# Another order of the four engines' calls in the prologue of a fused attention and mixture-of-experts block

**Trace summary.** How to read it: one execution, slowest core, us unless ns; L and a number is a source line. 1 busy time by engine, 2 the same in 40 slices (tenths; PEclk the granted TensorE clock), 3 DMA queues, 4 the chain that set the end, 5 groups by cost and what they waited for, 6 DMA issues and landing times.

```text
span 491.7 us, 11482 instructions
## 1 busy us (share of the span) xinstructions
PE 463.1 (94%) x3921; PEld 393.0 (80%) x3921; DVE 364.3 (74%) x707; ACT 307.7 (63%) x877; POOL 184.0 (37%) x220
## 2 busy tenths in 40 slices
PE   6968989999999988899999999999999999999994
PEld 6856777877777766678898888989898988889893
DVE  4757577745965598786878878788787887887873
ACT  1667767766776676633666767565665756666661
POOL 7154523742366248454322224322242223321121
PEclk9997999999999999999999999999999999999999
DMA  8720121320033016906578786868866797778661
GB/s 229 191 69 18 34 53 35 99 87 19 2 102 86 19 46 186 228 7 201 137 218 245 225 285 193 262 202 273 243 223 224 218 281 228 242 225 253 181 188 34
DMA packets 60184, 77.37 MB, mean 157 GB/s; under 512 B 6450, under 2 KB 41872, under 8 KB 60144
## 3 DMA queue, kind: packets, MB, share of 16 engines
q1 hardware_dynamic: 54320, 66.92, 46.3%
q0 software_dynamic: 5824, 9.93, 6.9%
HBM read 67.49 MB, written 10.21 MB: 158 GB/s over the span
## 4 chain that ended last, share of the span: by engine, by line
PE 59%; DVE 13%; issue 11%; ACT 7%; POOL 5%; DMA 4%; SPq 0%; DVEq 0%; ACTq 0%; POOLq 0%
PE bank L1888 9%; PE bank L1890 8%; PE bank L1889 8%; PE gate_banks L2556 8%; PE up_banks L2556 7%; PE gate_banks L2558 4%; PE up_banks L2558 4%; PE bank L2001 3%; ACT pr L851 3%; DMA xt<-in_x 2%; PE bank L2011 2%; POOL xn L527 2%; DMA staging<-in_L_ffn_gate_w 2%; ACT gu_hi L801 1%; PE gate_banks L1988 1%
## 5 line engine op out<-in xcount | busy, mean ns | idle before, releaser
L1133 DVE TENSOR_TENSOR gu_lo<-staging,gu_hi 128x1024 fp32r<-128x1024 f32 x64 | 78.2, 1223 | 15.0 <-ACT gu_hi L801 14.6
L546 POOL TENSOR_TENSOR pn<-pr,inv 100x400 f32<-100x400 f32 x64 | 54.3, 854 | 85.0 <-DVE inv L1390 65.2
L2556 PE MATMUL gate_banks<-x_hl,gu_hi 128*128 128x432 f32 x256 | 81.4, 373 | 0.4 <-DVE x_hl L1133 0.4
L2556 PE MATMUL up_banks<-x_hl,gu_hi 128*128 128x432 f32 x256 | 81.2, 372 | 0.0
L801 ACT ACTIVATE gu_hi<-staging 128x1024 fp32r<-128x1024 f32 x64 | 67.3, 1053 | 5.8 <-DMA staging<-in_L_ffn_gate_w 5.6
L2558 PE MATMUL gate_banks<-x_hl,gu_lo 128*128 128x216 f32 x256 | 67.2, 263 | 0.0
L2558 PE MATMUL up_banks<-x_hl,gu_lo 128*128 128x216 f32 x256 | 67.2, 262 | 0.0
L801 ACT ACTIVATE wkv_hi<-qT 128x432 fp32r<-128x432 f32 x32 | 18.1, 566 | 69.1 <-DVE qT L1849 69.1
L1888 PE MATMUL bank<-wq_hi,wkv_hi 128*108 128x512 f32 x128 | 51.0, 399 | 1.1 <-DVE wkv_lo L1133 0.7
L2556 PEld LDWEIGHTS gate_banks<-x_hl,gu_hi 128*128 128x128 f32 x256 | 48.1, 188 | 4.7 <-DVE x_hl L1133 0.9
L1890 PE MATMUL bank<-wq_hi,wkv_lo 128*108 128x512 f32 x128 | 50.4, 394 | 0.0
(11 more groups left out here) (298 smaller groups left out, 1111.9 us busy)
## 6 DMA issues: line engine op xcount, KB each, us to landing
staging<-in_L_ffn_gate_w SPq DMA_DIRECT2D x32, 512.0 KB, 5.9
staging<-in_L_ffn_up_w SPq DMA_DIRECT2D x32, 512.0 KB, 7.0
staging<-in_L_ffn_down_w SPq DMA_DIRECT2D x32, 512.0 KB, 4.2
x_rows<-x SPq DMA_DIRECT2D x8, 800.0 KB
xr<-in_x SPq DMA_DIRECT2D x16, 200.0 KB
xt<-in_x SPq DMA_DIRECT2D x3, 768.0 KB
staging<-in_L_xattn_Wq SPq DMA_DIRECT2D x1, 1024.0 KB, 7.7
x<-in_L_xattn_Wout SPq DMA_DIRECT2D x1, 1024.0 KB, 11.7
```

The source lines that it names most:

```text
L546: nc.gpsimd.tensor_tensor(pn[0:S, (c * NT + n) % DEEP], pr[0:S, n % 2], inv[0:S, n % HP].unsqueeze(2).to_broadcast([S, HP, S]), ALU.mult). ...
L1133: return nc.vector.tensor_tensor(dst, src, hi.bitcast(F32), ALU.subtract)
L2556: nc.tensor.matmul(pair[:, m, 0:2 * CAP], gu_hi[:, s, w, k, r], x_hl[:, :, k, 0:CAP], start=k == 0, stop=False, skip_group_check=True)
```

**Timings so far.**

- median of 3 runs: 495.49 us
- the profiled execution: 493.28 us
- its span: 491.7 us
- TensorE busy: 463.1 us (94%)
- VectorE busy: 364.3 us (74%)
- ScalarE busy: 307.7 us (63%)
- GpSimd busy: 184.0 us (37%)
- first expert product starts: 230.97 us

**Computes.**

```python
x = x + tanh(g_xattn[0]) * xattn(layernorm(x), ctx_512, Wq, Wkv_expand, Wout)
x = x + tanh(g_ffn[0]) * ffn(layernorm(x), router_w, gate_w, up_w, down_w)

def xattn(q, latent_kv, Wq, Wkv_expand, Wout):        # heads of 32, the first 100 of 361 context rows
    k, v = split(latent_kv @ Wkv_expand.T)
    attn = softmax(causal((q @ Wq.T) @ k.T / sqrt(32)))
    return (attn @ v) @ Wout.T

def ffn(x, router_w, gate_w, up_w, down_w):
    route = sigmoid(x @ router_w)
    e = argmax(route)
    return ((silu(x @ gate_w[e]) * (x @ up_w[e])) @ down_w[e]) * max(route)
```

**Modification.** The calls of the four engines' lists in the prologue are put in another order; the number of calls, their operands and the loop over units stay as they are, and the two waits on loaded constants and one repeated wait are moved or added. Function definitions are gathered ahead of the calls. The parts below are the head and the end of the lists; the calls of chunks 0 to 3 between them are shifted in the same manner, mostly by one to ten places (for one of them, `scores(2, 2)` on TensorE goes behind `query_part(3, 1, 3)`).

```diff
 @block.vector
             row_max(0, 0)
             row_max(0, 1)
             row_max(0, 2)
-            stats(2, 0)
+            split_token(1, 3)
             inverse(0, 0)
-            row_max(0, 3)
+            stats(2, 0)
             stats(2, 1)
-            stats(2, 2)
             inverse(0, 1)
-            split_token(1, 3)
+            split_context(1)
+            row_max(0, 3)
+            stats(2, 2)
             stats(2, 3)
-            inverse(0, 2)
             tokens_norm(2, 0)
             tokens_norm(2, 1)
...
             settled(place, 2, whole, 4)
-            split(0, 0, 0)
+            settled(place, 2, whole, 5)
+            rows_stats(3, 1)
+            keep_turned(3, 12)
+            keep_turned(3, 13)
+            residual(3, 2)
             keep_turned(3, 14)
             keep_turned(3, 15)
-            residual(3, 2)
-            settled(place, 2, whole, 5)
             rows_stats(3, 2)
...
             late_var(3)
+            split(0, 0, 0)
             late_shift(3)

 @block.scalar
             split_token(1, 3)
             exponentials(0, 0)
             exponentials(0, 1)
+            split_context(1)
+            keep_values(0, 0)
             exponentials(0, 2)
             exponentials(0, 3)
-            split_context(1)
+            keep_keys(1, 0)
+            nc.scalar.activation(tanh_x[:], gates[:, 0:1], ACT.Tanh).then_inc(tanh_done, 1)
             keep_values(0, 1)
-            keep_keys(1, 0)

 @block.tensor
-            pe.wait_ge(w_lo_done, 7)
-            values(0, 0)
             pe.wait_ge(w_lo_done, 10)
             turn_chunk(1, 0)
...
             scores(0, 0)
             pe.wait_ge(x_lo_done.sem, x_lo_done.after(1, 3))
             turn_chunk(1, 3)
-            pe.wait_ge(w_lo_done, 10)
             pe.wait_ge(x_lo_done.sem, x_lo_done.after(1, 4))
             turn_context(1)
+            pe.wait_ge(w_lo_done, 7)
+            values(0, 0)
             values(0, 1)
             turn_probs(0, 0)
+            turn_probs(0, 1)
+            pe.wait_ge(c_lo_done.sem, c_lo_done.after(1, 1))
+            key_tile(1, 0)
             mask_scores(0, 1)
             scores(0, 1)
-            pe.wait_ge(c_lo_done.sem, c_lo_done.after(1, 1))
-            key_tile(1, 0)
-            turn_probs(0, 1)
-            turn_probs(0, 2)
...
             project_part(3, 3, 2)
+            project_part(3, 3, 3)
             rank(3, last_parts[0])
-            project_part(3, 3, 3)
+            pe.wait_ge(rank_used.sem, rank_used.after(2, 1))
             pe.wait_ge(rank_used.sem, rank_used.after(3, 0))
```

More of the change, by code:

```diff
@@ L481, in _ @@
[L481 to L488, removed]
@@ L495, in _ @@
[L495 to L500, removed]
@@ new lines, in _ @@
+            exponentials(0, 6)
+            exponentials(0, 7)
+            split_output(0, 0)
+            split_token(2, 0)
+            keep_keys(1, 1)
+            exponentials(0, 8)
+            exponentials(0, 9)
+            keep_queries(1, 1)
+            split_token(2, 1)
+            keep_keys(1, 2)
+            exponentials(0, 10)
+            nc.scalar.activation(tanh_f[:], gates[:, 1:2], ACT.Tanh).then_inc(tanh_done, 1)
+            exponentials(0, 11)
+            keep_queries(1, 2)
@@ new lines, in _ @@
+            keep_values(0, 2)
+            split_token(2, 2)
+            split_output(0, 1)
+            split_token(2, 3)
+            exponentials(0, 12)
+            keep_keys(1, 3)
+            exponentials(0, 13)
+            exponentials(0, 14)
+            exponentials(0, 15)
+            keep_queries(1, 3)
+            keep_values(0, 3)
+            split_context(2)
+            split_output(0, 2)
+            keep_keys(2, 0)
+            keep_values(1, 0)
+            exponentials(1, 0)
@@ new lines, in _ @@
+            exponentials(1, 1)
+            exponentials(1, 2)
+            exponentials(1, 3)
+            split_output(0, 3)
+            keep_queries(2, 0)
+            split_token(3, 0)
+            exponentials(1, 4)
+            exponentials(1, 5)
+            keep_keys(2, 1)
+            exponentials(1, 6)
+            exponentials(1, 7)
+            keep_queries(2, 1)
+            keep_values(1, 1)
+            split_token(3, 1)
+            keep_normed(0, 0)
+            split_output(1, 0)
@@ new lines, in _ @@
+            keep_keys(2, 2)
+            exponentials(1, 8)
+            exponentials(1, 9)
+            exponentials(1, 10)
+            keep_queries(2, 2)
+            exponentials(1, 11)
+            keep_normed(0, 1)
+            split_token(3, 2)
+            keep_values(1, 2)
+            keep_normed(0, 2)
+            split_output(1, 1)
+            keep_normed(0, 3)
+            exponentials(1, 12)
+            keep_keys(2, 3)
+            exponentials(1, 13)
+            exponentials(1, 14)
@@ new lines, in _ @@
+            exponentials(1, 15)
+            keep_queries(2, 3)
+            keep_values(1, 3)
+            split_token(3, 3)
+            split_output(1, 2)
+            exp_logits(0)
+            exponentials(2, 0)
+            exponentials(2, 1)
+            exponentials(2, 2)
+            exponentials(2, 3)
+            split_context(3)
+            split_output(1, 3)
+            keep_values(2, 0)
+            keep_keys(3, 0)
+            exponentials(2, 4)
+            exponentials(2, 5)
@@ new lines, in _ @@
+            exponentials(2, 6)
+            exponentials(2, 7)
+            keep_queries(3, 0)
+            keep_values(2, 1)
+            keep_keys(3, 1)
+            split_output(2, 0)
+            keep_queries(3, 1)
+            keep_normed(1, 0)
+            exponentials(2, 8)
+            exponentials(2, 9)
+            keep_keys(3, 2)
+            exponentials(2, 10)
+            exponentials(2, 11)
+            keep_queries(3, 2)
+            keep_normed(1, 1)
+            keep_values(2, 2)
@@ new lines, in _ @@
+            keep_normed(1, 2)
+            split_output(2, 1)
+            exponentials(2, 12)
+            exponentials(2, 13)
+            keep_queries(3, 3)
+            keep_normed(1, 3)
+            exponentials(2, 14)
+            exponentials(2, 15)
+            keep_keys(3, 3)
+            keep_values(2, 3)
+            split_output(2, 2)
+            exponentials(3, 0)
+            exponentials(3, 1)
+            exp_logits(1)
+            exponentials(3, 2)
+            exponentials(3, 3)
@@ new lines, in _ @@
+            keep_values(3, 0)
+            split_output(2, 3)
+            exponentials(3, 4)
+            exponentials(3, 5)
+            exponentials(3, 6)
+            exponentials(3, 7)
+            keep_values(3, 1)
+            split_output(3, 0)
+            exponentials(3, 8)
+            exponentials(3, 9)
+            keep_normed(2, 0)
+            exponentials(3, 10)
+            exponentials(3, 11)
+            keep_values(3, 2)
+            keep_normed(2, 1)
+            split_output(3, 1)
@@ new lines, in _ @@
+            keep_normed(2, 2)
+            keep_normed(2, 3)
+            exponentials(3, 12)
+            exponentials(3, 13)
+            exp_logits(2)
+            exponentials(3, 14)
+            keep_values(3, 3)
+            exponentials(3, 15)
+            split_output(3, 2)
+            split(0, 0, 0)
+            keep_normed(3, 0, row_b)
+            keep_normed(3, 1, row_b)
+            keep_normed(3, 2, row_b)
+            split_output(3, 3)
+            exp_rows(3, last_parts[0])
+            norm_rows(3, last_parts[0])
@@ L1113, in _ @@
+            split(0, 0, 1)
+            split(0, 1, 1)
+            keep_normed(3, 3, row_b)
+            exp_rows(3, last_parts[1])
+            norm_rows(3, last_parts[1])
+            split(0, 1, 0)
+            split_first(0)
+            split_first(1)
             step(0, 0, None)
@@ new lines, in _ @@
+            keep_turned(3, 14)
+            keep_turned(3, 15)
+            rows_stats(3, 2)
+            first_rows_var(3)
+            low_output(3, 3)
+            choose_rows(3, last_parts[0])
+            first_rows_shift(3)
+            place_rows(3, last_parts[0], 0, 3)
+            in_first_unit(3)
+            residual(3, 3)
+            rows_stats(3, 3)
+            late_var(3)
+            split(0, 0, 0)
+            late_shift(3)
+            place_rows(3, last_parts[0], 3, 6)
+            choose_rows(3, last_parts[1])
@@ L1868, in _ @@
+            late_in_first_unit(3)
+            place_rows(3, last_parts[1], 0, 6)
+            split_first(0)
+            split_first(1)
+            split(0, 0, 1)
+            unit_counts()
             step(0, 0, (0, 1))
@@ new lines, in _ @@
+            turn_weights(7)
+            turn_weights(8)
+            key_tile(0, 2)
+            query_part(0, 2, 0)
+            turn_weights(9)
+            query_part(0, 2, 1)
+            query_part(0, 2, 2)
+            query_part(0, 2, 3)
+            pe.wait_ge(w_lo_done, 10)
+            turn_chunk(1, 0)
+            query_part(0, 3, 0)
+            query_part(0, 3, 1)
```

(331 more changed lines are left out.)

1767 lines of the change are left out of this document (634 added, 1133 removed).

**Forecast.** TensorE was taken to bound the kernel nearly everywhere. Taking 3 us for the head, nothing in between and 1 us for the end: 495.5 - 3 - 1 = 491.5 us, between 488 and 496.

**After the run.** New time over old: 0.993, so faster.

The changed kernel takes 492.46 us (median of 20 runs) against 495.64 us for the kernel before in the same comparison: a ratio of 0.993, 95% interval 0.9905 to 0.9954. That is some 3.5 us less. The profiled execution took 491.52 us, with a span of 489.8 us. (Lines of the kernel have moved: the products of three passes stand at L1880 to L1882, the expert products at L2135; the experiments move them by a few lines more.)

A forecast was written before the change was run, and what follows sets the result against it.

The forecast's parts named there:

- The bound: Nearly everywhere TensorE bounds the kernel; the change can win or lose only in idle time and granted clock before 231 us.
- The head's gain: Ahead of chunk 1's context transpose, moving VectorE's split starts closing the 4.98 us hole some 4 us earlier; net 3 us.
- the 2 us forecast: Ahead of the mask, about 2 us of idle time comes back in several pieces, as scores still need four exponential groups.
- 1 us for the clock: Around the hole before chunk 1's context transpose, shorter idle pieces should let the clock hold, worth about 1 us more.
- Chunks 1 to 3: Between the head and the end, calls are moved both ways and were counted as nothing.
- The end: Projection's last part fills the 1.0 us wait for ranks; VectorE's 1.2 us weight split moves into a wait: about 1 us.
- The strongest way to the other side: Later scores in chunks 1 to 3 delay exponentials; twelve batches each open 0.5 us, costing 6 us: 497.5 us.

**Why the total came out near the forecast and three of its steps did not.**

**The bound was right.** The forecast said that TensorE sets the pace, so that only idle time and clock ahead of the first expert product can change the time. The loop over units is about as full as before (59.4 of 60 us busy, against 59.7), and the first expert product starts 2.8 us earlier in the traces, beside 3.5 us in the timed runs. (Counted from the first transpose of weights, which waits for a load and starts at 10.50 us before and at 11.15 us after, it starts 3.5 us earlier.)

**The head's gain was put down to one call, and that step failed.** The head is the calls up to the third mask (a mask is the product that opens a batch's scores). The forecast gave it 3 us for moving VectorE's split of a token tile ahead of calls that wait for exponentials, as TensorE stood idle for 4.98 us there. The hole shrank to 1.65 us, and 1.74 us of idle time came back ahead of the next mask, near the 2 us forecast. But with that one call moved in the kernel before, the time did not change (ratio 1.001, 0.998 to 1.004): the next mask then waited 2.41 us for exponentials and the clock fell just the same. The changed order also puts three other TensorE calls into that wait, a product for values, one for keys and a transpose of probabilities; how much each of them brings was not tried. With the whole head TensorE came from the first to the third mask in 16.39 us, against 18.50 before: 2.1 us, so the size was near, though not by the split alone.

The forecast also counted 1 us for the clock, which shorter holes were to hold. That was not borne out as a rule. The clock stayed at 1.00 there in the changed kernel. With the same calls it fell to 0.50 for some 3 us in two other executions: in the changed kernel with the store put back (16.85 us to the third mask), and in the kernel before with the head of all four engines moved (17.45 us). The latter kernel took 0.9962 of before (0.9926 to 0.9998). In its trace the lead at the last mask was only 0.6 us; the clock cost some 1.1 us of the 2.1 (17.45 us against 16.39 with the same calls), and a wait for a load took a part of the rest. SyncE's issue of that load, the tokens of chunk 3, first in the kernel before, then in the changed one:

```profile
58.51 0.73 SPq L388 DMA_DIRECT2D xt<-in_x  x2
```

```profile
48.32 0.73 SPq L388 DMA_DIRECT2D xt<-in_x  x2
```

The load overwrites tokens that GpSimd must first have normalised. The change puts three of those normalisations ahead of four scalings of probabilities, the load goes out 10 us earlier, and the wait of VectorE for it (1.16 us) and of TensorE behind it (1.44 us) are gone. The new head in the old order leaves them where they were (1.49 and 1.75 us).

**Chunks 1 to 3 were counted as nothing, and that step missed the largest gain.** With the old head kept, the new order behind it brought TensorE to the last mask 4.5 us earlier (156.90 us from first to last mask, against 161.37). TensorE was idle for 1.5 us from 60 to 80 us before, and for 0.44 and 0.84 us in the next two stretches of 20 us; after the change all three are full. The holes were small: the longest from 60 to 180 us was 1.44 us, the next 0.76. Which of the moved calls closed each of them was not tried.

**The end was counted as 1 us won, and 4.1 us were lost; this step failed.** From the last mask to the first product the changed kernel takes 42.31 us, against 38.20. The main cause is one wait of VectorE: to write the scales of chunk 2 it needs the buffer from which the scales of chunk 1 are being stored. In the kernel before that store is issued at 195.8 us and VectorE comes to the buffer at 206.0 us; 10 us are enough. The change lets VectorE come at 195.8 us, but puts the store, on GpSimd, behind three more scalings of probabilities, at 191.9 us, and it lands 8.7 us later, while the weights of the first unit are being loaded (283 GB/s from 188 to 192 us). VectorE stands for 4.85 us, TensorE for 4.62 us, and the next twelve products of TensorE run from 202.08 to 207.12 us, nearly all at the lower clock; the same twelve took from 208.02 to 210.89 us before. With buffers of their own for chunk 2 the changed kernel took 486.09 us, 0.9788 of before (0.9724 to 0.9851). With only the store put back it took 487.19 us, 0.9828 (0.9759 to 0.9898). The same buffers in the kernel before made no difference (0.9999). So this is the main cause of the measured outcome: an order that wins 7 us was held to 3.5 us by one store that was issued too close to its buffer's next use. How much of the loss the clock adds to the hole is open, as with own buffers it fell to 0.50 from about 205 to 209 us without the hole.

The Trainium skill, "DMA: Bandwidth & Descriptors", section "Issuing engines are not separate DMA queues", says that transfers run on the same 16 DMA engines and interleave, whichever engine started them. The trace agrees as far as it can show: this store of 12.5 KB, issued by GpSimd, took 8.7 us to land beside loads of 512 KB that SyncE had issued, with the DMA engines 93% busy; the same store for chunk 0, at 154 us in the same trace, took 2.6 us with them 9% busy. How much of the 8.7 us is due to the loads was not tried by itself.

**The end's own small gain did not come.** The forecast took 1 us for a wait for ranks that would be filled and a weight split that moves into a wait. That wait of TensorE, 0.97 us, is gone, but the wait ahead of the second call for ranks grew from 0.37 to 1.21 us, and an earlier wait for VectorE from 0.16 to 0.81 us. From the transpose of chunk 3's third row tile to the first product the changed kernel takes 19.15 us, against 18.89.

**The strongest way to the other side did not happen.** It was that late scores would starve the exponentials for 6 us in all. TensorE's waits ahead of the masks are 1.2 us after the change, against 1.5 before.

The errors nearly cancel: the head and the chunks behind it brought 6.9 us instead of 3, and the end took 4.1 us instead of giving 1. The forecast of 491.5 us stands 1 us from the measured 492.46, and that is luck.

**What to carry to other kernels.**

When an order makes one engine faster, list what must land before it reuses a buffer, and measure the time from each store's issue to that reuse: here it shrank from 10.2 to 4.0 us, against 8.7 us to land, and more than half of the gain was gone. A hole that is closed alone may only be moved to the next wait, as with the one call here (ratio 1.001), so a hole should be priced together with the wait that follows it on the same engine. Small waits that recur through a long stretch can be worth more than the one large hole: here 4.5 us against some 2 us.

**What the runs showed of the hardware.**

The granted clock fell behind holes that were each short, and the same idle times gave different clocks. In the kernel before with one call of the head moved, TensorE was idle for 1.51, 0.64 and 2.41 us between 34 and 41 us with short work between them, and the clock was 0.50 (1.2 GHz) from 38 to 44 us. In the changed kernel it stayed at 1.00 (2.4 GHz) from 20 to 60 us, with idle times of 1.65, 0.57 and 1.17 us in the same place. In the kernel before with the whole head changed they were 1.65, 0.58 and 1.18 us, and there the clock fell to 0.50 from 42 to 44 us. In that same run it fell to 0.50 by 210 us behind idle times of 1.25 and 0.83 us; the kernel before has waits of 1.24 and 0.83 us at that place and stays at 1.00. In the changed kernel with own buffers for chunk 2 it was 0.50 from 206 to 208 us, behind idle times of 0.73 and 0.28 us and then 7 us in which TensorE was nearly always busy, in part with short transposes and products of 8 columns. The clock is therefore part of what a reordering wins or loses, and one trace does not settle it.
